# Last batch of a Mamba scan in two halves of its time, output stage of the first half beside the second

## The edit

The last batch's 16 steps keep their number, but each takes two states over 256 positions: eight steps for the first half of the time, then eight for the second. GpSimd saves the last h of the first half (hst), with which the second half's scans begin. The output stage is told by units: batches 0 to 2 whole, then the first and the second half of batch 3. The first half's stage (unit 3) runs beside the last steps, by offsets of 2.02 to 7.65 steps from the start of the second half; the second half's (unit 4) is the tail, with one tile mixed on VectorE and one summed by TensorE. All offsets of the order (FRONT, BACK, SUM, SPREAD, SETUP) have new values.

```diff
+UNITS = [(0, 0, NT), (1, 0, NT), (2, 0, NT), (3, 0, 2), (3, 2, NT)] + [(b, 0, NT) for b in range(NB)]
+LAST = 4
+BEGIN = [NS, 2 * NS, 3 * NS, 3 * NS + NS // 2]
+H2 = T // 2
+def paired(s):
+    return s // NS == NB - 1
+def part(s):
+    half, k = divmod(s % NS, NS // 2)
+    return slice(half * H2, (half + 1) * H2), half, k
...
-    for q in range(NB - 1):
-        placed += [(NS * (q + 1) + at, name, q) for name, at in BACK[q].items()]
+    for u in range(LAST):
+        placed += [(BEGIN[u] + at, name, u) for name, at in BACK[u].items()]
...
 TAIL = [
-    "vec_y0", "vec_y1", 10, "pe_wout", "vec_x2", "act_negmean", "act_rstd2", "norm2", 12, "pe_xT2", "act_h2T",
-    "pe_ra0", "pe_rb0", "sq_ra0", "sq_rb0", "pe_ra1", "pe_rb1", "sq_ra1", "sq_rb1", "pe_ra2", "pe_rb2", "sq_ra2", "sq_rb2",
-    "pe_ra3", "pe_rb3", "sq_ra3", "sq_rb3", "pe_c00", "pe_c01",
-    "vec_ranka", "act_sqrt", "count_ties", "vec_gate1", "act_gexp", "vec_rankb", "pe_base", "act_base",
-    "pe_c10", "pe_c11", "pe_c20", "pe_c21", "vec_gate2", "vec_any", "act_c20", "act_c21", "vec_mix0",
-    "pe_c30", "pe_c31", "act_c30", "act_c31", "pe_s2", "vec_mix1", "pe_any", "vec_half0", "sp_half0", "vec_flag", "pe_s3",
-    "vec_half1", "sp_half1"
+    "vec_y", 6, "pe_wout", "vec_x2", "act_negmean", "act_rstd2", "norm2", 12, "pe_xT2", "act_h2T",
+    "pe_ra0", "pe_rb0", "sq_ra0", "sq_rb0", "pe_ra1", "pe_rb1", "sq_ra1", "sq_rb1", "pe_base", "act_base", "pe_c00", "pe_c01",
+    "vec_ranka", "act_sqrt", "count_ties", "vec_gate1", "act_gexp", "vec_rankb", "pe_c10", "pe_c11", "vec_gate2",
+    "act_c10", "act_c11", "vec_mix", "vec_any", "pe_any", "pe_s1", "vec_half0", "sp_half0", "vec_half1", "sp_half1", "vec_flag"
 ]
...
+                    # GpSimd, a paired step
+                    if paired(s):
+                        _, half, k = part(s)
+                        if half == 0:
+                            pool.tensor_copy(hst[:, 2 * k:2 * k + 2],
+                                             hs[:, s % NHB].rearrange("p i (c t) -> p i c t", c=NH)[:, :, :, H2 - 1]
+                                             ).then_inc(saved_ready, 1)
...
+                # ScalarE
+                if paired(s):
+                    for i in range(2):
+                        act.wait_ge(scan_done, NH * (s - ND) + i + 1)
+                        for c in range(NH):
+                            act.activation(dA[:, s % ND, i, c * H2:(c + 1) * H2], delta[:, q % 2, c, ts], ACT.Exp,
+                                           scale=A[:, c, 2 * k + i:2 * k + i + 1]
+                                           ).then_inc(dA_some if c == 0 else dA_half if i == 0 else dA_ready, 1)
...
+                    # VectorE
+                    if paired(s):
+                        _, half, k = part(s)
+                        if half == 1:
+                            vec.wait_ge(saved_ready, k + 1)
+                        for i in range(2):
+                            vec.wait_ge(dA_half if i == 0 else dA_ready, s + 1)
+                            vec.wait_ge(dBx_ready, NH * s + i + 1)
+                            for c in range(NH):
+                                at = slice(c * H2, (c + 1) * H2)
+                                n = 2 * k + i
+                                vec.tensor_tensor_scan(hs[:, s % NHB, i, at], dA[:, s % ND, i, at], Dps[:, i, at],
+                                                       hst[:, n, c:c + 1] if half == 1 else 0.0, ALU.mult, ALU.add
+                                                       ).then_inc(scan_some if c == 0 else scan_done, 1)
...
+                # TensorE, broadcast of B
+                if paired(s):
+                    ts, _, k = part(s)
+                    for i in range(2):
+                        mm = pe.matmul(Bps[:, s % NBK, i * H2:(i + 1) * H2], selB[0:NR, 2 * k + i:2 * k + i + 1].to_broadcast([NR, P]),
+                                       bc[:, q % 2, ts], start=True, stop=True)
```

More of the change, by code:

```diff
@@ L150 @@
 EXPS = ("first", "scan", "last", "act_rstd1", "act_rstd2", "act_soft0", "act_soft1", "act_sqrt", "act_gexp")
+UNITS = [(0, 0, NT), (1, 0, NT), (2, 0, NT), (3, 0, 2), (3, 2, NT)] + [(b, 0, NT) for b in range(NB)]
+LAST = 4
+BEGIN = [NS, 2 * NS, 3 * NS, 3 * NS + NS // 2]
+BEFORE = [sum(j1 - j0 for _, j0, j1 in UNITS[:u]) for u in range(len(UNITS) + 1)]
+H2 = T // 2
[4 more added lines that the diff above has]
+    return slice(half * H2, (half + 1) * H2), half, k
 def plan():
     placed = [(at, name, 0) for name, at in SETUP.items()]
-    for q in range(NB - 1):
-        placed += [(NS * (q + 1) + at, name, q) for name, at in BACK[q].items()]
+    for u in range(LAST):
+        placed += [(BEGIN[u] + at, name, u) for name, at in BACK[u].items()]
     for q in range(1, NB):
@@ L175, in plan @@
     for name in TAIL:
-        order.append(("pe_busy", name) if isinstance(name, int) else (name, NB - 1))
+        order.append(("pe_busy", name) if isinstance(name, int) else (name, LAST))
     pieces = ["vec_top"]
@@ L183, in plan @@
         pieces += [f"sum{j}"]
-    unmasked = [(name, q) for q in range(NB, 2 * NB) for name in pieces + ["sum_s", "sum_g", "sum_x", "sp_out"]]
+    unmasked = [(name, u) for u in range(LAST + 1, LAST + 1 + NB) for name in pieces + ["sum_s", "sum_g", "sum_x", "sp_out"]]
     return order, unmasked
@@ L276, in adaln_mamba_experts, with scaled, summed, turn @@
         mean_negated = [sem(f"mean_negated{i}") for i in range(2)]
-        def scaled(q, j, i):
-            if q < NB - 1:
-                return NE * q + 2 * j + i + 1
-            if q == NB - 1:
-                return NE * (NB - 1) + 2 * (j - 2) + i + 1
-            return NE * (q - 1) + NE // 2 + 2 * j + i + 1
-        def turn(q):
-            return q if q < NB else q - 1
+        def scaled(u, j, i):
+            skipped = 1 if u >= LAST else 0
+            return 2 * (BEFORE[u] + j - skipped) + i + 1
+        def summed(u):
+            return BEFORE[u] if u <= LAST else BEFORE[u] - 2
+        def turn(u):
+            return u if u <= LAST else u - 1
         shared_banks = {}
@@ L296, in adaln_mamba_experts @@
                 ("pe_z0", q): (zgate_ready, 2 * q + 1), ("pe_z1", q): (zgate_ready, 2 * q + 2),
-                ("pe_ssm", q): (rest_ready, q + 1), ("pe_raw", q): (softin_ready, 2 * q + 2),
-                ("pe_wout", q): (x2_ready, q + 1), ("pe_xT2", q): (h2T_ready, q + 1), ("pe_base", q): (base_ready, q + 1),
-                **{(f"pe_ra{j}", q): (sqa_done, NT * q + j + 1) for j in range(NT)},
-                **{(f"pe_rb{j}", q): (sqb_done, NT * q + j + 1) for j in range(NT)}
-            })
-        shared_banks[("pe_base", NB - 1)] = (half_gated, 1)
+                ("pe_ssm", q): (rest_ready, q + 1), ("pe_raw", q): (softin_ready, 2 * q + 2)
+            })
+        for u in range(LAST + 1):
+            shared_banks.update({
+                ("pe_wout", u): (x2_ready, u + 1), ("pe_xT2", u): (h2T_ready, u + 1), ("pe_base", u): (base_ready, u + 1),
+                **{(f"pe_ra{j}", u): (sqa_done, BEFORE[u] + j + 1) for j in range(NT)},
+                **{(f"pe_rb{j}", u): (sqb_done, BEFORE[u] + j + 1) for j in range(NT)}
+            })
+        shared_banks[("pe_base", LAST)] = (half_gated, 1)
         for i in range(2):
@@ L306, in adaln_mamba_experts @@
             shared_banks[(f"pe_V{i}", 0)] = (M_ready, i + 1)
-        for q in range(2 * NB):
-            for j in range(NT):
-                for i in range(2):
-                    if q != NB - 1 or (j, i) in ((2, 1), (3, 0)):
-                        shared_banks[(f"pe_c{j}{i}", q)] = (ew_ready, scaled(q, j, i))
+        for u in range(len(UNITS)):
+            if u != LAST:
+                for j in range(NT):
+                    for i in range(2):
+                        shared_banks[(f"pe_c{j}{i}", u)] = (ew_ready, scaled(u, j, i))
         banks = bank_plan(order + unmasked, shared_banks)
@@ L366, in adaln_mamba_experts @@
         dx = sb("dx", [P, 2, NH, T])
+        hst = sb("hst", [P, NS, NH])
         dA = sb("dA", [P, ND, NH, T])
@@ L496, in count_ties @@
             eng.wait_ge(lt_ready, q + 1)
-            eng.tensor_tensor(lt[:, :, :, :], lt[:, :, :, :], eq[:, :, :, :], ALU.add).then_inc(cnt_ready, 1)
+            eng.tensor_tensor(lt[:, 0:nt], lt[:, 0:nt], eq[:, 0:nt], ALU.add).then_inc(cnt_ready, 1)
         def low(eng, q):
@@ L540, in piece @@
                     halves = NH if s < SHARED_FROM else 1
+                    if paired(s):
[4 more added lines that the diff above has]
+                                             ).then_inc(saved_ready, 1)
+                        pool.tensor_tensor(prod[:, s % NPB, 0:halves].rearrange("p i (c t) -> p i c t", c=NH),
+                                           hs[:, s % NHB, 0:halves].rearrange("p i (c t) -> p i c t", c=NH),
+                                           C_sb[:, s % NC].rearrange("p (i t) -> p i t", i=2)[:, 0:halves].unsqueeze(2
```

(214 more changed lines are left out.)

238 lines of the change are left out of this document (118 added, 120 removed), and 87 rows, old and new, of tables (BACK, FRONT, SPREAD, SUM).

## The computation

```python
# x: (4, 512, 128); D_INNER = 256, D_STATE = 16, 8 experts, top 2
h = layernorm(x) * (1 + ca) + sa
x_main, z = split(h @ W_in)
x_conv = silu(causal_depthwise_conv(x_main))
delta_raw, B_in, C_in = split(x_conv @ W_x)
delta = softplus(delta_raw * dt_w + dt_b)
dA, dBx = exp(delta * A), (delta * x_conv) * B_in
h_t = dA_t * h_{t-1} + dBx_t              # for each of 16 states, along 512 positions
y_t = sum over the states of h_t * C_t
x = x + ga * (((y + D * x_conv) * silu(z)) @ W_out)
h = layernorm(x) * (1 + cb) + sb
# gate: residual norm of h against 8 subspaces, softmax, mask over 1/8 and top 2
x = x + gb * (h @ Wp.T + bp + sum over e of w_e * (h @ We_e.T + be_e))
```

## Where the time went without the edit

| | us |
|---|---|
| median of three runs | 326.46 |
| the profiled execution | 327.42 |
| its span in the profile | 325.6 |
| VectorE busy | 286.0 |
| TensorE matmul busy | 289.9 |
| ScalarE busy | 236.0 |
| GpSimd busy | 243.2 |

### One profiled run, no edit

The page is one execution under the profiler, slowest core; times in us unless marked ns, Lnnn a source line. Parts: engine busy times, 40 slices in busy tenths (PEclk is TensorE's granted clock), DMA queues, the critical chain, the costliest instruction groups (busy, mean ns, idle before and its releaser), DMA issues. The chain is left out here.

```text
span 325.6 us, 4168 instructions
## 1 busy us (share of the span) xinstructions
PE 289.9 (89%) x852; PEld 136.4 (42%) x853; DVE 286.0 (88%) x480; ACT 236.0 (72%) x641; POOL 243.2 (75%) x174
## 2 busy tenths in 40 slices
PE   2992699998999999979999989998999997997993
PEld 2840444343333534343343443444443533453453
DVE  2447989999999999999999999999999999923884
ACT  2429579999989998939958989584898961914550
POOL 4030299899999999957999999994899997495000
PEclk9999579999999999999999999999999999998999
DMA  7600411312123212321113321231021330001001
GB/s 185 176 0 19 147 33 60 92 62 83 41 64 100 93 56 73 85 76 36 68 60 97 95 75 46 97 85 65 33 64 50 114 97 0 2 2 32 0 0 37
DMA packets 14857, 21.18 MB, mean 65 GB/s; under 512 B 1639, under 2 KB 6123, under 8 KB 14830
## 3 DMA queue, kind: packets, MB, share of 16 engines
q1 hardware_dynamic: 14830, 20.90, 21.2%
HBM read 19.71 MB, written 1.18 MB: 64 GB/s over the span
## 5 line engine op out<-in xcount | busy, mean ns | idle before, releaser
L541 POOL TENSOR_TENSOR prod<-hs,C_sb 128x1024 f32<-128x1024 f32 (+1 forms) x64 | 147.6, 2321 | 32.1 <-DVE hs L926 31.9
L926 DVE TENSOR_TENSOR_SCAN hs<-dA,Dps 128x512 f32<-128x512 f32 x128 | 148.5, 1201 | 0.0
L1180 PE MATMUL Yps<-prod,ident 128*128 128x512 f32 x256 | 119.3, 595 | 0.5 <-POOL prod L541 0.2
L655 ACT ACTIVATE dA<-delta,A 128x511 f32<-128x511 f32 x128 | 84.6, 726 | 9.8 <-DVE hs L926 5.0
L892 DVE TENSOR_TENSOR Dps<-dx,Bps 128x512 f32<-128x512 f32 x128 | 81.0, 677 | 1.9 <-PE Bps L1191 1.8
L1180 PEld LDWEIGHTS Yps<-prod,ident 128*128 128x128 f32 x256 | 47.6, 190 | 55.0 <-issue 45.9
L1191 PE MATMUL Bps<-bc,selB 96*128 96x512 bf16 x64 | 24.9, 390 | 19.1 <-DVE Dps L892 11.3
L852 ACT ACTIVATE ew<-G,w 128x128 f32<-128x128 f32 x104 | 28.2, 417 | 12.0 <-PE G L1347 8.1
L1312 PE MATMUL G<-M,h2T 128*128 128x512 f32 x64 | 32.5, 625 | 1.8 <-issue 0.9
L1250 PE MATMUL G<-hT,Wc 128*128 128x512 f32 (+3 forms) x64 | 28.6, 592 | 0.0
L1347 PE MATMUL G<-W,h2T 128*128 128x512 f32 x52 | 26.6, 591 | 0.0
(11 more groups left out here) (170 smaller groups left out, 390.1 us busy)
## 6 DMA issues: line engine op xcount, KB each, us to landing
C_sb<-rows_dram SPq DMA_DIRECT2D x64, 256.0 KB, 3.1
x_sb<-in_x SPq DMA_DIRECT2D x4, 256.0 KB, 5.7
out<-x_sb SPq DMA_DIRECT2D x3, 256.0 KB, 2.3
W<-in_W SPq DMA_DIRECT2D x1, 576.0 KB, 7.0
wm<-in_wmod SPq DMA_DIRECT2D x1, 384.0 KB, 3.7
Win<-in_W_in SPq DMA_DIRECT2D x1, 256.0 KB, 4.2
ew<-in_VgT SPq DMA_DIRECT2D x1, 256.0 KB, 6.3
out<-x_sb SPq DMA_DIRECT2D x2, 128.0 KB, 2.6
```

The source lines that it names most:

```text
L541: pool.tensor_tensor(prod[:, s % NPB, 0:halves], hs[:, s % NHB, 0:halves], C_sb[:, s % NC].unsqueeze(1).to_broadcast([P, halves, T]), ALU. ...
L655: act.activation(dA[:, s % ND, h, 1:T], delta[:, q % 2, h, 1:T], ACT.Exp, scale=A[:, h, n:n + 1]).then_inc(dA_half if h == 0 else dA_ready, 1)
L926: vec.tensor_tensor_scan(hs[:, s % NHB, h], dA[:, s % ND, h], Dps[:, h], 0.0, ALU.mult, ALU.add).then_inc(scan_done, 1)
L1180: mm = pe.matmul(Yps[:, h], ident[:, :], prod[:, s % NPB, h], start=False, stop=(n == NS - 1))
```

## On the chip

The kernel now needs 2.0% more time.

The changed kernel takes 332.73 us (median of four runs, 332.35 to 333.32); the kernel before 326.12 us (median of four runs). The ratio is 1.0199, with a 95% interval of 1.0167 to 1.0230: slower by 2.0%, outside the predicted 317.5 to 329 us and on the other side.

What follows compares the result with a forecast made beforehand. The prediction took VectorE to bound the last batch's steps, with TensorE hardly freer. From 326.5 us it took 12.7 for the tail, added 6.5 of VectorE work and 3 of stalls: 323.3 us, range 317.5 to 329.

Steps and rivals of the forecast that it cites:

- The tail saves 12.7 us: Behind the last scan: half the tail's work moves beside the last eight steps, saving 12.7 us in three parts.
- From y to the residual products: First part of the tail: half-sized y, output projection, normalisation and transposes save about 3.8 us of 9.1.
- The residual stage: Second part of the tail, 297.25 to 308.5 us: losing its second two tiles saves 4 us.
- From the gating to the last output operation: Third part of the tail: one mixed tile, half the expert products and smaller gating operations save 4.9 us.
- Smaller scans cost 2 us: Last batch's steps: 32 extra scans at an estimated 0.06 us fixed cost each add 2 us.
- The first half's output work costs VectorE 4.5 us: Last batch on VectorE: the first half's y, sum, statistics and gating add about 4.5 us.
- Stalls of 3 us: Last batch: the first half's chain, squeezed into under six steps, adds 3 us of stalls.
- TensorE's 10 us nearly fit: Last batch: TensorE's added 10 us nearly fit into 2.6 us idle in 42 plus 6.5 us of lengthening.
- Nothing changes ahead of the last batch: First three batches: the prediction gave them no term, so no change in time.
- The forecast's other side: Last batch: full TensorE stops the in-order scans, stalls 9 us instead of 3, 329 us; slower by over 0.5% had chance 0.24.

## Afterwards

### Why the prediction was wrong

The forecast was 323.3 us, from a saving of 12.7 us in the tail behind the last scan, 6.5 us more work on VectorE in the last batch, 3 us of stalls there, and nothing elsewhere. The kernel took 332.73 us against 326.12. By spans of the two profiled executions, everything behind the last scan gave 12.1 us; the last batch cost 3.4 us for smaller scans, 4.1 us for the added work and 6.5 us of waits; and the three batches ahead of it cost 3.8 us: 5.7 us more in all. The steps that failed are the stalls, and the batches ahead of the last, which stood at nothing.

**The main cause of the outcome** is the last batch: from its first to the end of its last scan it grew from 63.5 to 77.5 us, 14.0 us, more than the 12.1 us by which everything behind it shrank. VectorE had no room there (41.7 of 42 us busy before), so whatever was moved beside the scans was added to them, with waits on top. Another 3.8 us were lost ahead of the last batch.

- *The tail saves 12.7 us.* The total came close (12.1 us) by luck, since its parts missed both ways. From y to the residual products it gave 3.2 us for 3.8 forecast. The residual stage gave 5.6 us for 4: its eight matmul records took 3.67 us at a granted clock of 1.00, where the first eight before had taken 5.38 us at 0.68, which was not forecast. From the gating to the last output operation it gave 1.3 us for 4.9. Another 2.1 us came from stretches that the forecast left out, 0.4 ahead of y and 1.7 behind the last output operation. The end gave little because TensorE's sum of the second tile stood behind the product of the mask test, and ran at a clock of 0.50 after 3.9 us without matmuls. With those two swapped the stretch from y to the last output operation fell from 23.2 to 19.9 us and the ratio to the kernel before from 1.020 to 1.008.
- *Smaller scans cost 2 us.* Mis-sized: 3.4 us. The fixed cost, taken as 0.06 us for each extra scan, was nearly right: a step with two more scans went from 3.42 to 3.50 us, 0.04 us for each. What was left out is the starting value: a scan that begins from the saved h takes 0.72 us, one that begins from 0 takes 0.66, which makes a step 3.75 us. That this is the operand's price is read from the two groups of scans in one trace; it wasn't tried alone.
- *The first half's output work costs VectorE 4.5 us.* Right: about 4.1 us.
- *Stalls of 3 us.* This is a step that failed, in size and in cause: 6.5 us. I looked for them at TensorE. In the last batch VectorE stood idle for TensorE for only 0.9 us, and for GpSimd for 2.5. GpSimd's 14 us of sums for batch 2 had run behind the last scan, where they were free. Now most of them stood in its queue ahead of the gate of the first half. VectorE waited 2.0 us for a tie count of 0.9 us in that queue, and its operations with two operands in SBUF stretched beside GpSimd's (eq from 0.28 to 1.35 us). With GpSimd's sums for batch 2 cut to one column each, eq came back to 0.28 us, the wait for the tie count fell to 0.85 us, and the last scans began 3.7 us earlier. The kernel as a whole gained only 1.4 us by the medians, since VectorE then waited 4.95 us for TensorE. The Trainium skill, "SBUF — State Buffer", section "Who interferes with whom", says that a VectorE instruction with two SBUF inputs contends with a GpSimd instruction that reads SBUF. The trace agrees: lt, eq and prod stretched, while the scans, with one tensor operand in PSUM, kept 0.66 and 0.72 us.
- *TensorE's 10 us nearly fit.* As the changed kernel stands, the amount was not what held the last batch. With the first half's large products cut to an eighth the kernel gained nothing (ratio 1.026 against 1.020, with intervals that overlap): TensorE stood idle for 5 us, waiting for a bank that is freed behind VectorE's gate, the granted clock fell to 0.50, and the sums behind took 4.4 us instead of 3.6. The amount counts only once GpSimd's sums are out of the way: with both cut the last sums began 2.3 us earlier than with GpSimd's alone, and the lower clock took 1.7 us of that back.
- *Nothing changes ahead of the last batch.* This step also failed; it was never put as a term, although the diff replaces every offset. The new offsets, put into the unsplit kernel, begin the last batch at 223.6 us instead of 220.2 (that kernel took 346.84 us in all, since its unsplit last batch suits them badly). In the changed kernel, 2.6 us of the 3.8 are idle time in front of y of batch 1, and about 1 us more is an lt of 3.05 us for 2.10 beside GpSimd. Taking it back alone does not help, though: with the old offsets the split kernel begins the last batch at 220.3 us, needs 5.2 us more from there to y of the tail, and has a ratio of 1.024. With these two sets of offsets, the early loss is part of the price of the crowded last batch.

The forecast's other side, 9 us of stalls and 329 us, had the right sign, but named a full TensorE as the reason, where the waits were for GpSimd in the main. It came out too low, since it too held nothing for the first three batches.

### What to carry to other kernels

To move work out of a serial tail, beside a stage whose engine is busy for 99% of its time, is to add it to that stage; count also what free-running work of other engines (here the sums on GpSimd) loses its place there. Look at each engine's in-order queue, not at its idle share: a 0.4 us broadcast behind a product that waited for ScalarE cost VectorE 3.8 us. If a diff also replaces a tuned table of offsets, price the stretches that it does not otherwise touch as open.

### What the runs showed of the hardware

- A busy VectorE may be standing still. An eq of 128x128 took 0.28 us with GpSimd idle and 1.35 us beside a GpSimd product, and an lt of 128x256 took 3.05 us beside GpSimd's work, where one with GpSimd idle took 0.43; the profile counts all of it as busy.
- A scan whose starting value is read from SBUF took 0.72 us, one that starts from a constant 0.66 us, at 256 positions.
- Less work on TensorE lengthened the work behind it: after 4.9 us without a matmul the granted clock was 0.50 in the next 2.5 us, and eight records that took 3.60 us at full clock took 4.43. In the changed kernel's tail 3.9 us without a matmul had the same effect: 16 records took 3.5 us at granted clocks of 0.50 and 0.60, and 1.95 us at 1.00 in the kernel before.
